# A two-layer graph network: the layer's last clear moved behind its stores, and one more tile in three laps of each layer made by matmul

## The chip, the cores and the metric

The kernel runs on one core of a Trainium2 chip. The metric is the device time of one execution in microseconds (us); less is better. TensorE is called PE here (PEld for its weight loads), VectorE DVE, ScalarE ACT, GpSimd POOL, and SyncE SP, which computes nothing and issues DMAs.

## The reference

There are 3125 nodes with 128 features, and 50000 edges, sorted by their destination node. Each edge has a source, a destination, one of four types and a weight. A layer takes the source's row for every edge, multiplies it with the matrix of the edge's type, scales it and adds it into the destination's row.

```python
def _rgcn_conv(x, src, dst, edge_type, edge_weight, W, root, bias):
    xj = x[src]
    m = jnp.zeros((xj.shape[0], W.shape[2]), dtype=x.dtype)
    for r in range(W.shape[0]):
        mask = (edge_type == r).astype(x.dtype)[:, None]
        m = m + mask * (xj @ W[r])
    m = m * edge_weight[:, None]
    out = jax.ops.segment_sum(m, dst, num_segments=x.shape[0])
    return out + x @ root + bias
...
ew = (edge_weight - edge_weight.min()) / (edge_weight.max() - edge_weight.min() + 1e-08)
h = jax.nn.relu(_rgcn_conv(h, src, dst, edge_type, ew, W1, root1, b1))
h = _rgcn_conv(h, src, dst, edge_type, ew, W2, root2, b2)
```

The input h of the first layer is relu(layernorm(x)), and the result is x + h.

## The kernel before

**Tiles, groups, laps.** The edges lie in tiles of 128, one edge to a partition. Four tiles are a group, and four groups (slots s = 0 to 3) are a lap of 16 tiles; a layer (l = 0, 1) has 24 laps and two more groups at its end. A pair of tiles shares a window of 24 destination nodes. The sums are taken before the matrices are applied: a tile's 128 source rows stand in `gathered`, `select` holds for each edge its weight in the column of its destination and type, and PE multiplies the two into `window_ps` (L995, `sum_group` L1010). DVE adds each window into `sums` (`add_window` L732), which holds four sums for each node. When a block of 128 nodes is complete, PE multiplies its sums with the four matrices (`relations` L1093) and adds the root term; ACT (layer 0) or DVE (layer 1) makes the new rows from it.

**Where a tile's rows come from.** Most come by an indirect DMA that POOL issues, one for each tile (`gather_tile` L412, issue at L414). POOL's program is nothing but these issues in order, with a wait for a free slot ahead of each group (`slot_free` L418): the windows of the group that used the slot a lap ago must be summed. The last tile (k = 3) of slots 1, 2 and 3 is made by PE: it multiplies a one-hot matrix of the sources with all 3125 rows, which stand in SBUF as two parts (`parts`). So a lap has 13 gathers instead of 16; this begins in lap 2 of layer 0 and in lap 0 of layer 1. In a few laps the last tile of slot 0 (laps 4, 8, 12, 16, 20, 24) comes row by row on SP's DMA queue, and the third tile of slot 0 (laps 8, 13, 18, 24) row by row on ACT's queue.

**A tile by matmul.** ACT copies the sources of the three tiles side by side (`place_cols` L499); PE turns them so that they lie along the free axis (`spread_sources` L1045, into `sources_ps`); DVE compares them with the node numbers of 13 blocks (a long piece) or of 12 (a short one) and so builds half of a one-hot matrix (`build_piece` L753, at L764); PE multiplies a piece with the parts, one matmul of 256 columns to a block, 25 in the two halves (`gather_piece` L1036, at L1040); DVE adds the two parts into the tile (`join_parts` L769, at L775). A lap has six pieces, q = 0 to 5. `source_onehot` holds one long and one short piece, so DVE builds a piece only when PE is done with the one of the same half before it.

**The order.** Each engine's order is written out by hand, in DVE's `lap_of_groups` (L912) and PE's (L1124): the pieces 0 to 2 of a lap are multiplied at the end of the lap before, around the group of slot 3; pieces 3 and 4 follow the group of slot 0, and piece 5 that of slot 1. DVE builds pieces 0 to 4 of a lap in the lap before. PE's program runs on one queue, so a piece that is not built holds up what stands behind it.

**The boundary.** SP stores each new block (`store_block` L364), and behind each fourth block of layer 0 clears the sums of these four blocks with a 1 MB DMA from a tile of zeros (L371): the layer after adds into the same `sums`. The last clear, behind block 23, is issued ahead of the last store, that of block 24 (L386). POOL begins the gathers of layer 1 when all 25 stores have landed (L438). DVE waits for all six clears ahead of the first join of layer 1 (L895); SP then goes on with the row fetches.

Of the kernel before, what the change touches and what calls it, by code (L numbers as in the profile page):

```python
# [28 lines left out]
P = 128  # L29
N_NODES = 3125  # L30
N_EDGES = 50000
F = 128
R = 4
BLOCKS = -(-N_NODES // P)
NODES = BLOCKS * P
GROUP = 4
# [16 lines left out]
PIECES = len(MATMUL_SLOTS) * len(HALVES)  # L53
PARTS = 2
# [16 lines left out]
def gnn_kernel(nc, x_rows, x_blocks, src, rowwise_src, act_row_src, dst, window_base, edge_type, edge_weight, constants,  # L71
# [11 lines left out]
    with ctx:  # L83
# [54 lines left out]
        source_cols = sb("source_cols", [P, len(MATMUL_SLOTS)])  # L138
# [137 lines left out]
        def by_matmul(l, lap, s):  # L276
            return s in MATMUL_SLOTS and matmul_lap(l, lap)

        def piece_number(l, lap, q):

            return (lap - MATMUL_FROM[l]) * PIECES + q

        def matmul_number(l, lap, s):

            return (lap - MATMUL_FROM[l]) * len(MATMUL_SLOTS) + MATMUL_SLOTS.index(s)
# [12 lines left out]
        def rowwise_so_far(l, lap):  # L298
            return sum(before <= lap for before in ROWWISE_LAPS[l] + ACT_ROW_LAPS)
# [26 lines left out]
        def _(sp):  # L326
# [36 lines left out]

            def store_block(l, fin, b):  # L364
# [3 lines left out]
                if fin is regular_finish[0] and (b + 1) % CLEARED_BLOCKS == 0:  # L368

                    first = b + 1 - CLEARED_BLOCKS  # L370
                    sp.dma_start(sums_of[:, :, first * P:(b + 1) * P],  # L371
                                 zeros[:, None, 0:CLEARED_BLOCKS * P].to_broadcast([P, R, CLEARED_BLOCKS * P])
                                 ).then_inc(fin["sums_released"], 16)

            def store(l, fin):
# [10 lines left out]
                sp.dma_start(goes[LAST * P:N_NODES, :], made[0:LAST_NODES, LAST * F:]).then_inc(fin["stored"], 16)  # L386
                flag = flag_value(sp) if fin is regular_finish[l] else None
# [75 lines left out]
        def _(act):  # L463
# [35 lines left out]
            def place_cols(l, lap):  # L499
# [6 lines left out]
                nc.scalar.copy(source_cols[:, :], tiles[:, MATMUL_SLOTS[0]:, GROUP - 1]  # L506
# [138 lines left out]
        def _(dve):  # L645
# [107 lines left out]
            def build_piece(l, lap, q):  # L753
# [5 lines left out]
                k, blocks = q // len(HALVES), HALVES[q % len(HALVES)]  # L759
                if q == 0:  # L760
# [4 lines left out]
                                        sources_ps[:, None, k * P:(k + 1) * P].to_broadcast([P, count, P]),  # L765
# [3 lines left out]
            def join_parts(l, lap, s):  # L769

                dve.wait_ge(matmul_gathered[l], (matmul_number(l, lap, s) + 1) * len(HALVES))
                if not is_static(lap) or lap > 0:
# [3 lines left out]
                                        in_=gather_ps[MATMUL_SLOTS.index(s)][:, 0:PARTS * F].rearrange("p (q f) -> p f q", f=F),  # L776
# [108 lines left out]
            for l in range(2):  # L885
# [26 lines left out]
                def lap_of_groups(lap):  # L912
# [8 lines left out]
                    piece(lap + 1, 0)  # L921
                    join(lap, 3)
                    piece(lap + 1, 1)
# [12 lines left out]
                    piece(lap + 1, 2)  # L936
                    piece(lap + 1, 3)
# [315 lines left out]
```

## Time and profile before

| | us |
|---|---|
| median of 3 runs | 806.15 (805.7 to 806.48) |
| profiled execution, its own time | 805.43 |
| its span, first to last instruction | 803.6 |
| POOL: gathers, busy and "issue" between them | 574.9 + 180.9 |
| PE / weight loads / DVE / ACT busy | 723.2 / 699.2 / 669.4 / 572.3 |
| granted TensorE clock, mean | 0.993 |

The profile is one execution, recorded by instruction; its time is the span and what lies around it. A line such as L414 is the line of the kernel that issued an instruction. The idle time before an instruction is put down to whatever released it: another engine's instruction, a DMA that landed, or "issue" where no wait is seen. The chain of waits follows the last instruction back through these releasers. Matmuls overlap, so a run of them is read from its start to the start of the next work, not from the sum of their durations.

### The profile page before, as it was taken

The numbers are of one execution on the slowest core, as the hardware profiler recorded it, in microseconds if no ns is written. First come the engines' busy times: TensorE is split into PE (matmuls) and PEld (weight loads), VectorE is DVE, ScalarE is ACT, GpSimd is POOL, SyncE is SP. The second block draws the span as 40 slices with busy tenths as digits, with TensorE's granted clock in tenths as the row PEclk, the third lists the DMA queues.
The fourth block names the chain that finished last, engine by engine and source line by source line (L and its number), as shares of the span: only waits on it lengthen the run. The fifth ranks groups of instructions, "written<-read, shape, count | busy, mean of one in ns | idle before, by whom it ended". The sixth has DMA issues, their size and how long they took to land.

```text
span 803.6 us, 21993 instructions
## 1 busy us (share of the span) xinstructions
PE 723.2 (90%) x5829; PEld 699.2 (87%) x5829; DVE 669.4 (83%) x1023; ACT 572.3 (71%) x1731; POOL 593.5 (74%) x631
## 2 busy tenths in 40 slices
PE   0489999999999989999978899899889989989997
PEld 0489899989999979999868899889889989889886
DVE  7878888988998879889368888889889888879982
ACT  7787777777877758778377677667767767758661
POOL 7777777777777777777647777777777777777774
PEclk9999999999999999999989999999999999999999
DMA  7422232232232232232222222222222222222221
GB/s 239 127 54 60 61 115 59 62 112 59 63 112 62 60 110 60 62 111 60 57 88 55 58 59 60 59 63 62 59 62 60 59 60 62 59 59 60 63 60 46
DMA packets 41292, 58.67 MB, mean 73 GB/s; under 512 B 13788, under 2 KB 27088, under 8 KB 41168
## 3 DMA queue, kind: packets, MB, share of 16 engines
q0 software_dynamic: 19968, 40.93, 19.5%
q1 hardware_dynamic: 19008, 15.60, 6.2%
q8 instruction: 47, 0.77, 0.4%
q10 hardware_dynamic: 2192, 0.73, 0.4%
q14 instruction: 77, 0.63, 0.3%
HBM read 46.08 MB, written 4.84 MB: 63 GB/s over the span
## 4 chain that ended last, share of the span: by engine, by line
POOL 42%; PE 22%; issue 18%; DVE 7%; SPq 5%; DMA 4%; ACT 1%; DVEq 0%; POOLq 0%
POOL gathered L414 42%; PE gather_ps L1040 9%; PE window_ps L995 6%; SPq L304 4%; DVE source_onehot L764 3%; DMA gathered<-rows,src_sb 3%; PE edge_ps L1040 2%; PE block_ps L1095 2%; SPq L307 1%; ACT h_rows L478 1%; PE block_ps L1075 1%; PE block_ps L1107 1%; DMA rows<-h_rows 1%; PE block_ps L1073 1%; DVE gathered L775 1%
## 5 line engine op out<-in xcount | busy, mean ns | idle before, releaser
L414 POOL DMA_INDIRECT gathered<-rows,src_sb x608 | 574.9, 946 | 196.2 <-issue 180.9
L764 DVE TENSOR_TENSOR source_onehot<-other_block_ps,constants_sb 128x1664 fp32r<-128x1664 f32 (+1 forms) x276 | 497.9, 1818 | 19.9 <-PE edge_ps L1040 13.7
L533 ACT ACTIVATE select<-constants_sb,key 128x96 f32<-128x96 f32 x766 | 224.9, 364 | 152.3 <-PE window_ps L995 132.5
L541 ACT ACTIVATE select<-select,weight,minus_weight 128x96 f32<-128x96 f32 x766 | 298.0, 457 | 30.9 <-issue 5.4
L1040 PE MATMUL gather_ps<-parts,source_onehot 128*128 128x256 f32 x2300 | 311.7, 290 | 1.1 <-DVE source_onehot L764 1.1
L1040 PEld LDWEIGHTS gather_ps<-parts,source_onehot 128*128 128x128 f32 x2300 | 286.4, 193 | 2.2 <-DVE source_onehot L764 2.2
L995 PE MATMUL window_ps<-select,gathered 128*128 128x96 f32 x1492 | 201.0, 277 | 37.1 <-DMA gathered<-rows,src_sb 30.3
L995 PEld LDWEIGHTS window_ps<-select,gathered 128*128 128x128 f32 x1492 | 185.0, 194 | 47.5 <-issue 27.4
L1040 PE MATMUL edge_ps<-parts,source_onehot 128*128 128x256 f32 x1150 | 158.0, 292 | 6.5 <-DVE parts L783 5.1
L740 DVE TENSOR_TENSOR sums<-sums,window_ps 128x96 f32 x392 | 98.4, 251 | 77.2 <-PE window_ps L995 52.0
L1040 PEld LDWEIGHTS edge_ps<-parts,source_onehot 128*128 128x128 f32 x1150 | 145.4, 195 | 11.3 <-DVE parts L783 5.6
L775 DVE TENSOR_REDUCE gathered<-gather_ps 128x128 f32<-128x256 f32 x92 | 38.6, 420 | 27.4 <-PE gather_ps L1040 26.7
L1095 PE MATMUL block_ps<-W_sb,sums 128*128 128x128 f32 x368 | 48.6, 275 | 0.0
L1095 PEld LDWEIGHTS block_ps<-W_sb,sums 128*128 128x128 f32 x368 | 44.8, 192 | 0.0
L1055 PE MATMUL other_block_ps<-constants_sb,source_cols 128*128 128x128 f32 x138 | 23.8, 282 | 0.1
L1075 PE MATMUL block_ps<-root_sb,block_cols 128*128 128x128 f32 x92 | 20.2, 300 | 0.0
L775 DVE TENSOR_REDUCE gathered<-edge_ps 128x128 f32<-128x256 f32 x46 | 19.2, 418 | 0.0
L408 POOL DMA_INDIRECT h_rows<-x_rows,src_sb x16 | 15.4, 963 | 5.0 <-issue 4.6
L995 PE MATMUL window_ps<-select,h_rows 128*128 128x96 f32 x32 | 7.4, 428 | 12.9 <-DVE select L851 7.3
L995 PEld LDWEIGHTS window_ps<-select,h_rows 128*128 128x128 f32 x32 | 7.0, 331 | 13.2 <-DVE select L851 7.4
L565 ACT ACTIVATE h_rows<-block_ps 128x128 f32<-128x128 f32 x23 | 6.3, 274 | 14.4 <-PE block_ps L1095 14.2
L1075 PEld LDWEIGHTS block_ps<-root_sb,block_cols 128*128 128x128 f32 x92 | 14.0, 190 | 2.8
(92 smaller groups left out, 216.5 us busy)
## 6 DMA issues: line engine op xcount, KB each, us to landing
rowwise_rows<-rows SPq DMA_DIRECT2D x1536, 0.5 KB
act_rows<-rows ACTq DMA_DIRECT2D x1024, 0.5 KB
gathered<-rows,src_sb POOLq DMA_INDIRECT x608, 2.6
sums<-zeros SPq DMA_DIRECT2D x6, 1024.0 KB
x_sb<-x_blocks SPq DMA_DIRECT2D x5, 320.0 KB, 5.7
rows<-h_rows SPq DMA_DIRECT2D x5, 320.0 KB, 2.7
rows<-h_rows SPq DMA_DIRECT2D x24, 64.0 KB
out_rows<-h_rows SPq DMA_DIRECT2D x24, 64.0 KB
```

The lines of the kernel that those rows point to most:

```text
L304: eng.dma_start(table[p:p + 1, buffer, :].bitcast(mybir.dt.uint8), row).then_inc(done, 16)
L414: nc.gpsimd.indirect_dma_start(out=gathered[:, s, k, :], out_offset=None, in_=rows[l], in_offset=bass.IndirectOffsetOnAxis(ap=src_sb[:, t: ...
L533: last = nc.scalar.activation(select[:, s, k, :], numbers[:, 0:COLS], ACT.Abs, bias=key[:, ds(g * GROUP + k, 1)], scale=-1.0)
L541: last = nc.scalar.activation(select[:, s, k, :], select[:, s, k, :], ACT.Relu, bias=weight[:, ds(g * GROUP + k, 1)], scale=minus_weight[: ...
L740: nc.vector.tensor_tensor(its_sums, its_sums, window_ps[s % 2][:, j * COLS:(j + 1) * COLS] .rearrange("p (r n) -> p r n", r=R), ALU.add).t ...
L764: nc.vector.tensor_tensor(source_onehot[:, blocks, :], sources_ps[:, None, k * P:(k + 1) * P].to_broadcast([P, count, P]), node_id[:, bloc ...
L775: nc.vector.tensor_reduce(out=gathered[:, s, GROUP - 1, :], in_=gather_ps[MATMUL_SLOTS.index(s)][:, 0:PARTS * F].rearrange("p (q f) -> p f ...
L995: return nc.tensor.matmul(window_ps[s % 2][:, j * COLS:(j + 1) * COLS], gathered[:, s, k, :] if rows_of is None else rows_of, select[:, s, ...
L1040: last = nc.tensor.matmul(gather_ps[q // len(HALVES)][:, 0:PARTS * F], source_onehot[:, b, :], parts[l][:, b, :, :].rearrange("p q f -> p ...
L1055: last = nc.tensor.transpose(sources_ps[:, k * P:(k + 1) * P], source_cols[:, k:k + 1].to_broadcast([P, P]), identity[:, :])
L1075: nc.tensor.matmul(product[:, 0:F], block_cols[:, :], root_sb[l][:, :], start=(l == 1), stop=False).then_inc(fin["rooted"], 1)
L1095: last = nc.tensor.matmul(product[:, 0:F], sums_of[:, r, b * P:(b + 1) * P], W_sb[l][:, r * F:(r + 1) * F], start=False, stop=(r == R - 1))
```

## The change

In three laps of each layer (5, 10, 15 and 3, 7, 11) the last tile of slot 0 is made by PE as well, so POOL issues 12 gathers there instead of 13. Such a lap has eight pieces, numbered from -2; the pieces -2, -1 and 0 come ahead of the group of slot 3 in the lap before, and 1 and 2 behind it; DVE joins the tile of slot 0 still in the lap before. Its product uses the bank of slot 2. ACT copies the sources of four tiles in every lap; PE turns the fourth only in these laps. The counts that PE waits for follow from that; `piece_number` and `matmul_number` become sums over the laps before. At the boundary SP issues the last clear of layer 0 behind the last store and behind a wait for all stores.

```diff
+EXTRA_LAPS = ((5, 10, 15), (3, 7, 11))
...
-        source_cols = sb("source_cols", [P, len(MATMUL_SLOTS)])
+        source_cols = sb("source_cols", [P, SLOTS])
...
         def by_matmul(l, lap, s):
-            return s in MATMUL_SLOTS and matmul_lap(l, lap)
+            return s in MATMUL_SLOTS and matmul_lap(l, lap) or s == 0 and lap in EXTRA_LAPS[l]
+
+        def slots_by_matmul(l, lap):
+            return range(SLOTS) if lap in EXTRA_LAPS[l] else MATMUL_SLOTS
+
+        def first_piece(l, lap):
+
+            return -len(HALVES) if lap in EXTRA_LAPS[l] else 0
+
+        def product_bank(s):
+
+            return MATMUL_SLOTS.index(s) if s in MATMUL_SLOTS else 1
...
+            def clear_sums(fin, b):
+
+                first = b + 1 - CLEARED_BLOCKS
+                sp.dma_start(sums_of[:, :, first * P:(b + 1) * P],
+                             zeros[:, None, 0:CLEARED_BLOCKS * P].to_broadcast([P, R, CLEARED_BLOCKS * P])
+                             ).then_inc(fin["sums_released"], 16)
+
             def store_block(l, fin, b):
...
-                if fin is regular_finish[0] and (b + 1) % CLEARED_BLOCKS == 0:
-
-                    first = b + 1 - CLEARED_BLOCKS
-                    sp.dma_start(sums_of[:, :, first * P:(b + 1) * P],
-                                 zeros[:, None, 0:CLEARED_BLOCKS * P].to_broadcast([P, R, CLEARED_BLOCKS * P])
-                                 ).then_inc(fin["sums_released"], 16)
+                if fin is regular_finish[0] and (b + 1) % CLEARED_BLOCKS == 0 and b + 1 < LAST:
+                    clear_sums(fin, b)
...
                 sp.dma_start(goes[LAST * P:N_NODES, :], made[0:LAST_NODES, LAST * F:]).then_inc(fin["stored"], 16)
+                if fin is regular_finish[0]:
+
+                    sp.wait_ge(fin["stored"], 16 * BLOCKS)
+                    clear_sums(fin, LAST - 1)
...
-                nc.scalar.copy(source_cols[:, :], tiles[:, MATMUL_SLOTS[0]:, GROUP - 1]
+                nc.scalar.copy(source_cols[:, :], tiles[:, :, GROUP - 1]
...
-                                        in_=gather_ps[MATMUL_SLOTS.index(s)][:, 0:PARTS * F].rearrange("p (q f) -> p f q", f=F),
+                                        in_=gather_ps[product_bank(s)][:, 0:PARTS * F].rearrange("p (q f) -> p f q", f=F),
...
-                    piece(lap + 1, 0)
+                    ahead = first_piece(l, lap + 1) if lap + 1 < LAPS else 0
+                    piece(lap + 1, ahead)
                     join(lap, 3)
-                    piece(lap + 1, 1)
+                    piece(lap + 1, ahead + 1)
...
-                    piece(lap + 1, 2)
-                    piece(lap + 1, 3)
-                    add_windows(l, g + 2, 2)
-                    first_split(g + 2)
-                    add_window(l, g + 3, 3, 0)
+                    if ahead < 0:
+
+                        piece(lap + 1, 0)
+                        join(lap + 1, 0)
+                        piece(lap + 1, 1)
+                        add_windows(l, g + 2, 2)
+                        piece(lap + 1, 2)
+                        add_window(l, g + 3, 3, 0)
+                        piece(lap + 1, 3)
+                    else:
+                        piece(lap + 1, 2)
+                        piece(lap + 1, 3)
+                        add_windows(l, g + 2, 2)
+                        first_split(g + 2)
+                        add_window(l, g + 3, 3, 0)
...
+                elif s == 0:
+                    fetched = GROUP * (turn + 1 - started) - rowwise_so_far(l, turn)
+                    pe.wait_ge(rows_gathered[l][s], 16 * fetched)
+                    if by_matmul(l, turn, s):
+                        pe.wait_ge(matmul_rows_ready[l], matmul_number(l, turn, s) + 1)
...
-                for k in range(len(MATMUL_SLOTS)):
-                    last = nc.tensor.transpose(sources_ps[:, k * P:(k + 1) * P],
-                                               source_cols[:, k:k + 1].to_broadcast([P, P]), identity[:, :])
+                for s in slots_by_matmul(l, lap):
+                    last = nc.tensor.transpose(sources_ps[:, s * P:(s + 1) * P],
+                                               source_cols[:, s:s + 1].to_broadcast([P, P]), identity[:, :])
...
-                    piece(lap + 1, 0)
-                    piece(lap + 1, 1)
+                    for q in range(first_piece(l, lap + 1), 2 if first_piece(l, lap + 1) == 0 else 1):
+                        piece(lap + 1, q)
                     sum_group(l, lap * SLOTS + 3, 3, lap)
-                    piece(lap + 1, 2)
+                    for q in range(2 if first_piece(l, lap + 1) == 0 else 1, 3):
+                        piece(lap + 1, q)
```

## Rows read from the trace of the kernel before

**Rows 1.** Part 1 of the page: busy time, share and instructions of each engine.

```profile
PE 723.2 (90%) x5829; PEld 699.2 (87%) x5829; DVE 669.4 (83%) x1023; ACT 572.3 (71%) x1731; POOL 593.5 (74%) x631
```

**Rows 2.** Part 5 of the page: group, count, busy us, mean ns, idle before.

```profile
L414 POOL DMA_INDIRECT gathered<-rows,src_sb x608 | 574.9, 946 | 196.2 <-issue 180.9
```

**Rows 3.** Waits of POOL, whole span: total us, times, longest.

```profile
POOL gathered L414 <- DMA rows<-h_rows: 11.0, 1, 11.0
POOL gathered L414 <- PE window_ps L995: 4.3, 14, 0.3
```

**Rows 4.** Chain of waits, first layer, one lap: start, length, what.

```profile
119.03 3.01 PE gather_ps L1040 x25
...
125.60 1.68 DVE source_onehot L764
...
134.05 3.01 PE gather_ps L1040 x25
```

**Rows 5.** Busy time of each engine in one lap of either layer.

```profile
119.03:134.05 15.02, 14.96 (x126) 14.50 (x125) 13.61 (x20) 12.01 (x39) 11.36 (x13) 1.00 0.27 71
...
543.80:558.30 14.50, 14.43 (x123) 14.19 (x122) 13.35 (x20) 11.05 (x35) 10.84 (x13) 1.00 0.23 59
```

**Rows 6.** Waits of PE, first layer from lap 4 on (89 to 404 us).

```profile
PE window_ps L995 <- DMA gathered<-rows,src_sb: 6.6, 8, 2.8
```

**Rows 7.** Waits of PE in the second layer (404 to 803 us).

```profile
PE window_ps L995 <- DMA gathered<-rows,src_sb: 23.7, 27, 2.5
```

**Rows 8.** Timeline of the boundary between the layers: start, length, engine, work.

```profile
403.29 0.62 SPq L371 DMA_DIRECT2D sums<-zeros  x1
...
404.02 0.41 SPq L386 DMA_DIRECT2D rows<-h_rows  x1
...
409.56 0.94 POOL L414 DMA_INDIRECT gathered<-rows,src_sb  x1 [10.97 <-DMA rows<-h_rows]
...
413.56 1.89 DVE L764 TENSOR_TENSOR source_onehot<-other_block_ps,constants_sb 128x1664 fp32r<-128x1664 f32 x1 [0.24 <-PE gather_ps L1040]
```

**Rows 9.** Lines L386 and L396: durations in ns, first and last start.

```profile
L386 SPq DMA_DIRECT2D out_rows<-h_rows x1: 258/258/258, 800.4 to 800.4; - x1
...
L396 SPq COMPARE_BRANCH  x2: 45/49/53, 409.3 to 802.8; - x2
```

**Rows 10.** Chain of waits, lap 17 of the first layer.

```profile
288.90 6.13 DMA gathered<-rows,src_sb
```

**Rows 11.** Part 6 of the page: gathers, count, median us from issue to landing.

```profile
gathered<-rows,src_sb POOLq DMA_INDIRECT x608, 2.6
```

**Rows 12.** Timeline of PE and DVE in lap 6 of the first layer.

```profile
122.76 0.51 PE L1055 MATMUL other_block_ps<-constants_sb,source_cols 128*128 128x128 f32 x3
...
123.38 1.89 DVE L764 TENSOR_TENSOR source_onehot<-other_block_ps,constants_sb 128x1664 fp32r<-128x1664 f32 x1
125.19 0.41 DVE L775 TENSOR_REDUCE gathered<-gather_ps 128x128 f32<-128x256 f32 x1
125.52 1.75 DVE L764 TENSOR_TENSOR source_onehot<-other_block_ps,constants_sb 128x1536 fp32r<-128x1536 f32 x1
...
133.97 0.42 DVE L775 TENSOR_REDUCE gathered<-edge_ps 128x128 f32<-128x256 f32 x1
```

**Rows 13.** Waits of PE, first layer, laps 5 to 14 (104 to 257.5 us).

```profile
PE window_ps L995 <- DMA gathered<-rows,src_sb: 2.0, 3, 1.1
```

**Rows 14.** Timeline of PE and POOL, first group of laps 15 and 16.

```profile
256.70 1.10 PE L995 MATMUL window_ps<-select,gathered 128*128 128x96 f32 x8 [0.49 <-DMA gathered<-rows,src_sb]
...
266.43 0.94 POOL L414 DMA_INDIRECT gathered<-rows,src_sb  x1 [0.30 <-issue]
```

**Rows 15.** Timeline of SP around two clears in the first layer.

```profile
172.33 0.62 SPq L371 DMA_DIRECT2D sums<-zeros  x1
...
288.68 0.63 SPq L371 DMA_DIRECT2D sums<-zeros  x1
```

More of the change, by code:

```diff
@@ L276, in by_matmul @@
         def by_matmul(l, lap, s):
-            return s in MATMUL_SLOTS and matmul_lap(l, lap)
+            return s in MATMUL_SLOTS and matmul_lap(l, lap) or s == 0 and lap in EXTRA_LAPS[l]
[5 more added lines that the diff above has]
+            return MATMUL_SLOTS.index(s) if s in MATMUL_SLOTS else 1
         def piece_number(l, lap, q):
-            return (lap - MATMUL_FROM[l]) * PIECES + q
+            earlier = [PIECES - first_piece(l, before) for before in range(MATMUL_FROM[l], lap)]
+            return sum(earlier) + q - first_piece(l, lap)
         def matmul_number(l, lap, s):
-            return (lap - MATMUL_FROM[l]) * len(MATMUL_SLOTS) + MATMUL_SLOTS.index(s)
+            earlier = [len(slots_by_matmul(l, before)) for before in range(MATMUL_FROM[l], lap)]
+            return sum(earlier) + list(slots_by_matmul(l, lap)).index(s)
         def raw_groups(l):
@@ L298, in rowwise_so_far @@
         def rowwise_so_far(l, lap):
-            return sum(before <= lap for before in ROWWISE_LAPS[l] + ACT_ROW_LAPS)
+            return sum(before <= lap for before in ROWWISE_LAPS[l] + ACT_ROW_LAPS + EXTRA_LAPS[l])
         def fetch_row(eng, l, start, table, buffer, p, done):
@@ L758, in build_piece @@
                     dve.wait_ge(matmul_gathered[l], before + 1)
-                k, blocks = q // len(HALVES), HALVES[q % len(HALVES)]
-                if q == 0:
+                s, blocks = q // len(HALVES) + 1, HALVES[q % len(HALVES)]
+                if q == first_piece(l, lap):
                     dve.wait_ge(sources_spread[l], lap - MATMUL_FROM[l] + 1)
@@ L764, in build_piece @@
                 nc.vector.tensor_tensor(source_onehot[:, blocks, :],
-                                        sources_ps[:, None, k * P:(k + 1) * P].to_broadcast([P, count, P]),
+                                        sources_ps[:, None, s * P:(s + 1) * P].to_broadcast([P, count, P]),
                                         node_id[:, blocks, None].to_broadcast([P, count, P]),
@@ L1020, in sum_group @@
                 else:
-                    fetched = GROUP * (turn + 1 - started) - (rowwise_so_far(l, turn) if s == 0 else 0)
+                    fetched = GROUP * (turn + 1 - started)
                     pe.wait_ge(rows_gathered[l][s], 16 * fetched)
@@ L1039, in gather_piece @@
                 for b in range(BLOCKS)[HALVES[q % len(HALVES)]]:
-                    last = nc.tensor.matmul(gather_ps[q // len(HALVES)][:, 0:PARTS * F], source_onehot[:, b, :],
+                    last = nc.tensor.matmul(gather_ps[product_bank(q // len(HALVES) + 1)][:, 0:PARTS * F], source_onehot[:, b, :],
                                             parts[l][:, b, :, :].rearrange("p q f -> p (q f)"),
@@ L1050, in spread_sources @@
                 if not is_static(lap) or lap > MATMUL_FROM[l]:
-                    pe.wait_ge(onehot_ready[l], piece_number(l, lap, 0))
+                    pe.wait_ge(onehot_ready[l], piece_number(l, lap, first_piece(l, lap)))
                 elif l == 1:
                     pe.wait_ge(regular_finish[0]["staged"], BLOCKS - 1)
-                for k in range(len(MATMUL_SLOTS)):
-                    last = nc.tensor.transpose(sources_ps[:, k * P:(k + 1) * P],
-                                               source_cols[:, k:k + 1].to_broadcast([P, P]), identity[:, :])
+                for s in slots_by_matmul(l, lap):
+                    last = nc.tensor.transpose(sources_ps[:, s * P:(s + 1) * P],
+                                               source_cols[:, s:s + 1].to_broadcast([P, P]), identity[:, :])
                 last.then_inc(sources_spread[l], 1)
```

## The prediction

> **What bounds the kernel now.** I read the page from its first part down, then asked the trace stage by stage. PE is busy 90% of the span and POOL 74% [rows 1], so the shares of the whole don't name the bound. The costliest group and the waits of POOL say more: 608 gathers of 0.95 us each with 181 us of "issue" before them, 0.30 each, so one gather costs 1.25 us [rows 2]; and POOL waits for nothing else but the layer boundary (11.0 us) and 14 slot waits no longer than the usual 0.3 [rows 3]. So POOL issues back to back in both layers: a lap of 13 gathers is 16.2 us, of 12 it is 15.0, of 11 it is 13.7.
>
> But the first layer has a second bound. The chain of waits passes the run of 25 matmuls that opens a lap at 119.03 and again at 134.05, through PE and DVE alone [rows 4]; the laps before and after repeat this at 89.00, 104.01 and 149.06, 15.01 or 15.02 us each time. In such a lap PE is busy 14.96 of 15.02 us and DVE 13.61 [rows 5]: DVE builds a piece, PE multiplies it, and each waits for the other. So in this layer PE trails POOL after its late start and catches up only slowly. From lap 4 to the layer's end PE waits for gathers 8 times, 6.6 us in all, 2.8 the longest [rows 6]. That is all the room this layer has for more PE work. In the second layer the same waits are 23.7 us in 27 times [rows 7], and a lap that PE filled took 14.50 us [rows 5]: there POOL alone is the bound.
>
> At the boundary SP issues the 1 MB clear at 403.29 and the last store behind it at 404.02; POOL starts again at 409.56, released by that store [rows 8]. SP's own branch behind the same wait stands at 409.3. In the second layer, which has no clears, that store is issued at 800.4 and the branch follows at 802.8 [rows 9].
>
> **The change, part by part.** The sum is made against the profiled execution, 805.4 us (span 803.6), which lies 0.7 under the median of the runs, 806.15.
>
> *Last clear behind the stores.* From store to release it is 5.3 us now (404.0 to 409.3) and 2.4 us where no clear is ahead (800.4 to 802.8) [rows 8, 9]: minus 2.9 us for POOL's restart. Bounds: nothing, if it is not the clear that holds the store; minus 3.7, if the store landed in 1.6 us. I take 2.9, the same instruction measured. SP then issues the clear behind its wait; queued behind that on SP are the flag's read and the row fetches for lap 4, four laps ahead of their use. DVE waits for the clear before its first join, but stands behind pieces that end at 415.45 (413.56 + 1.89 [rows 8]), 6 us after the stores are down now and 9 after they are down then; store and clear together took 5.3 to 6.0 us, so the wait costs nothing, and without that cover it would be an us or two of DVE in a stretch where POOL is the bound. The first gathers run beside the clear: one that ran beside an earlier clear landed after 6.1 us [rows 10], where 2.6 is the median [rows 11]. That can make the first group up to 3.5 us late for PE, not for POOL, which issues on; PE repays it as below.
>
> *Six gathers less.* 3 x 1.25 = 3.7 us of POOL's time in each layer, if POOL still never waits.
>
> *What PE and DVE take over.* Each of the six laps gets 25 more matmuls, one more transpose, two more pieces and a join. PE: a run of 25 is 3.01 us [rows 4], a transpose 0.17 (0.51 for three [rows 12]): 3.2 us. DVE: from the first piece of a lap to the next lap's first join (123.38 to 133.97) it works without a gap over 0.2 [rows 12]; a long piece adds 1.81 there (123.38 to 125.19), a join 0.33 (125.19 to 125.52), a short piece 1.75 less the same overlap of 0.08, so 1.67: 3.8 us. Followed through in the new order with these durations, PE's waits move: the third piece of its run is ready 0.7 us after PE is free, the fifth 0.5 us after, against 0.3 us of such waiting in the lap as it is. PE ends the lap 4.0 us later, DVE 3.7 to 3.8. Bounds: 3.2 (PE's work alone) and 4.4 (PE's work with both waits in full). I take 4.0, from the hand-off.
>
> *First layer.* Laps 5, 10 and 15 put PE back by 3 x 4.0 = 12.0 us. Of that the waits for gathers can repay 6.6 [rows 6], as PE comes later and POOL does not. What remains at the end of the layer, where PE's last windows and products set the end, is plus 5.4 us; by the bounds 9.6 - 6.6 = plus 3.0, and 13.2 - 6.6 = plus 6.6. POOL's 3.7 us come to nothing here: before lap 16 PE has met 2.0 us of those waits [rows 13] and is 12.0 - 2.0 = 10.0 late; from the window that frees a slot (256.70 + 1.10) to POOL's first gather into it (266.43) are only 8.6 us [rows 14]. So POOL starts to wait for slots, 1.4 + 3.7 = about 5 us in all, and ends the layer 1.4 later than now, still 4.0 earlier against PE.
>
> The Trainium skill (Perfetto Trace Analysis, Identifying the Most-Contended Engine) holds matmul busy time for a poor measure of TensorE's headroom and weight-load busy time for a good one; weight loads fill 14.50 of the 15.02 us [rows 5], so by that rule half a us of every lap would be free, and the sum would be the third rival's.
>
> *Second layer.* Each of laps 3, 7 and 11 puts PE back by 4.0, less the half us that a lap of 12 gathers leaves (15.0 against 14.5); a full lap repays 16.2 - 14.5 = 1.7. The debt is highest after lap 11, near 6 us, under the 8.6 of the slots, and gone by lap 17. POOL never waits: minus 3.7 us.
>
> The copy of four columns for three, and the product in another bank, cost nothing: ACT is not on the chain in these laps [rows 4].
>
> *Sum:* 5.4 - 2.9 - 3.7 = minus 1.2 us: 804.2 for a profiled execution, **804.9** for the median. About 0.2%, 1.6 us, can be told from no change: under 804.5 is faster, over 807.8 slower. The forecast lies inside, 0.4 from the edge.
>
> **The rivals.**
> *PE's work alone counts.* DVE's extra steps fit in, 3.2 us a lap: first layer plus 3.0, total minus 3.6, 802.5. For it: DVE is busy 1.4 us less than PE in a lap [rows 5]. Against: DVE has no gap where the pieces are added [rows 12].
> *The boundary gives nothing.* The store is slow for another reason, or the clear beside the first gathers takes back what it gave: plus 1.7, 807.9. Against: the same store in 2.4 us. That the change does not do what it says is no case of its own: the loop of gathers counts the tile out, and POOL waits on the stores alone.
> *PE has room in every lap.* 0.5 us (15.02 less 14.50 [rows 5]) x 18 laps from 5 to 22 = 9 us repay the 5.4 and leave POOL the bound: minus 3.7 in each layer and minus 2.9, total minus 10.3, 795.9. Against: four laps of 15.01 to 15.02 with no wait for rows in them [rows 4]; with room they would have been shorter.
> *Slower: the clears' hits come back.* PE's two longest waits in the first layer, 2.8 [rows 6] and 1.1 [rows 13], follow the clears of 288.68 and 172.33 [rows 15]. A clear goes out when PE's block is staged, so it moves along with PE, and POOL, held at its slots, moves too. If the rows land as late against PE as now, 3.9 of the 6.6 us are not repaid: plus 9.3 in the first layer, total plus 2.7, 808.9. It decides from the point where POOL's lead over PE in lap 17 is under the 3.5 us by which a clear delays a gather. Against: PE is then some 8 us later against POOL than now (10.0 - 1.4).
>
> **How the numbers follow.** Forecast 0.55, with 803 to 807 its own range; PE alone 0.16; boundary 0.09; room 0.08; clears 0.12. Faster: 0.22 of the forecast's 0.55, 0.15 of PE alone, all of room: 0.45. Slower: 0.10 of clears, 0.02 of the boundary, 0.01 of the forecast: 0.13. Same: the rest, 0.42. The range, 801.0 to 807.9, holds the forecast, PE alone and half of the boundary's case; it leaves out room and clears.
>
> **What would show each step.** POOL x602, 0.30 us before each; at the boundary POOL's release 2.4 us after the last store's issue; the second layer's gathers 3.7 us shorter in all. In the first layer the laps that build the extra tile take 19.0 us, their neighbours 15.0; PE's waits for gathers there go to near nothing, and POOL's waits on windows rise by some 5 us. I am wrong if that layer ends earlier than now, if those laps are nearer 18 or 20 us, or if PE still waits for gathers beside clears.

## The result and the profile after

The change takes the median from 806.36 to 804.33 us (22 runs of each): a ratio of 0.9977, with a 95% interval of 0.9971 to 0.9983, or 1.4 to 2.3 us less. The forecast was 1.2 less. The profiled execution took 803.76 us, its span 802.0, against 805.43 and 803.6 before.

The shares of the page come first, then the gathers' row (its columns as in rows 2).

```profile
PE 739.1 (92%) x5985; PEld 715.7 (89%) x5985; DVE 688.9 (86%) x1041; ACT 571.3 (71%) x1731; POOL 588.5 (73%) x625
...
PE 45%; DVE 20%; issue 14%; POOL 11%; SPq 5%; DMA 2%; ACT 1%; DVEq 1%
...
L435 POOL DMA_INDIRECT gathered<-rows,src_sb x602 | 570.0, 947 | 199.7 <-issue 177.9
```

Six gathers are gone, and PE has 156 matmuls more (6 x 26). The second line is the page's chain of work that ended last: POOL and its issues have a quarter of it, PE and DVE two thirds. In the kernel before, the same line gave POOL and its issues 60%:

```profile
POOL 42%; PE 22%; issue 18%; DVE 7%; SPq 5%; DMA 4%; ACT 1%; DVEq 0%; POOLq 0%
```

**Boundary.** The timeline of SP and POOL (start, length, work, idle time before):

```profile
408.85 0.26 SPq L403 DMA_DIRECT2D rows<-h_rows  x1
411.25 0.62 SPq L381 DMA_DIRECT2D sums<-zeros  x1
...
411.49 0.94 POOL L435 DMA_INDIRECT gathered<-rows,src_sb  x1 [10.15 <-DMA rows<-h_rows]
```

From the last store's issue to POOL's restart it is 2.64 us, where it was 5.54 (404.02 to 409.56 [rows 8]). The same two rows give the first layer's balance: its last store goes out 4.83 us later than before (408.85 against 404.02). POOL's last gather of the layer ends at 411.49 - 10.15 = 401.34; before it was 409.56 - 10.97 = 398.59, so POOL is 2.75 late.

**A lap with the extra tile.** The chain of waits from 89 to 125 us, first layer (start, length, what), lap 5's extra tile being made in the lap that begins at 88.93:

```profile
88.93 3.02 PE gather_ps L1077 x25
...
97.64 1.47 DVE source_onehot L785
...
99.77 1.67 DVE source_onehot L785
...
101.99 1.81 DVE source_onehot L785
103.84 1.81 PE gather_ps L1077 x13
...
108.25 3.01 PE gather_ps L1077 x25
```

It is 19.32 us from one run of 25 to the next (88.93 to 108.25). The laps behind it are again 15.0, as the chain from 120 to 140 us shows (its second run is cut off by the end of this window):

```profile
123.27 3.01 PE gather_ps L1077 x25
...
138.28 1.81 PE gather_ps L1077 x15
```

The run that stood at 119.03 [rows 4] stands at 123.27: one such lap puts PE 4.24 us back. Between 97.6 and 103.8 the chain goes through three pieces of DVE, one behind the other. That is the hand-off: PE waits there for what DVE builds.

The tiles of laps 10 and 15 are made in the laps that begin at 168.76 and 248.85 (the chain from 165 to 192 and from 245 to 272 us):

```profile
168.76 3.01 PE gather_ps L1077 x25
...
188.06 3.01 PE gather_ps L1077 x25
...
248.85 3.01 PE gather_ps L1077 x25
...
257.19 0.48 DVE regular L731
...
268.75 3.01 PE gather_ps L1077 x25
```

The first takes 19.30 us. The second takes 19.90: in it DVE has one more small step to do (L731, part of the check on the edges), and it stands in the chain between two pieces. An ordinary lap with such a step takes 15.51 (218.33 to 233.84). PE's timeline shows the longest wait of either kind of lap:

```profile
99.50 1.82 PE L1077 MATMUL edge_ps<-parts,source_onehot 128*128 128x256 f32 x13 [0.46 <-DVE source_onehot L785]
...
260.01 1.82 PE L1077 MATMUL edge_ps<-parts,source_onehot 128*128 128x256 f32 x13 [1.07 <-DVE source_onehot L785]
```

**Who waits.** The waits of POOL in the first layer (84 to 402 us) and of PE in the first (89 to 409) and second layer (409 to 802): total us, times, longest.

```profile
POOL gathered L435 <- issue: 73.5, 241, 0.3
POOL gathered L435 <- PE window_ps L1027: 8.6, 8, 2.6
```

```profile
PE edge_ps L1077 <- DVE source_onehot L785: 2.2, 4, 1.1
PE gather_ps L1077 <- DVE source_onehot L785: 1.5, 7, 0.3
...
PE window_ps L1027 <- DMA gathered<-rows,src_sb: 10.9, 11, 2.1
```

In the first layer PE's waits for gathers are gone (6.6 in 8 before [rows 6]) and POOL waits for slots instead (4.3 in 14 in the whole of before [rows 3], none longer than an ordinary issue). In the second layer PE's waits for gathers fall from 23.7 to 10.9 us [rows 7]: PE has less room there, but still room.

**Second layer.** The last gather of the timeline, before and then after:

```profile
794.22 0.94 POOL L414 DMA_INDIRECT gathered<-rows,src_sb  x1 [0.31 <-issue]
```

```profile
792.79 0.94 POOL L435 DMA_INDIRECT gathered<-rows,src_sb  x1 [0.30 <-issue]
```

From POOL's restart to its last gather it is 381.30 us (411.49 to 792.79), and was 384.66 (409.56 to 794.22): 3.36 less.

### The profile page after: what moved, and what is told of

Its sections match the earlier page's. It is cut to its first block, busy times and chain, and to the rows that moved or that the text cites. A ratio compares the mean times of both kernels' runs of the same rounds, so it can differ in the third digit from the quotient of the medians.

```text
span 802.0 us, 22329 instructions
## 1 busy us (share of the span) xinstructions
PE 739.1 (92%) x5985; PEld 715.7 (89%) x5985; DVE 688.9 (86%) x1041; ACT 571.3 (71%) x1731; POOL 588.5 (73%) x625
## 4 chain that ended last, share of the span: by engine, by line
PE 45%; DVE 20%; issue 14%; POOL 11%; SPq 5%; DMA 2%; ACT 1%; DVEq 1%
PE gather_ps L1077 20%; DVE source_onehot L785 13%; PE window_ps L1027 11%; POOL gathered L435 11%; PE edge_ps L1077 5%; SPq L318 4%; PE block_ps L1132 4%; DVE gathered L796 2%; DVE sums L761 2%; PE block_ps L1112 1%; SPq L321 1%; DMA gathered<-rows,src_sb 1%; PE block_ps L1110 1%; PE block_ps L1144 1%; ACT h_rows L499 1%
## 5 line engine op out<-in xcount | busy, mean ns | idle before, releaser
L785 DVE TENSOR_TENSOR source_onehot<-other_block_ps,constants_sb 128x1664 fp32r<-128x1664 f32 (+1 forms) x288 | 519.8, 1816 | 17.5 <-PE edge_ps L1077 9.1
L1077 PE MATMUL gather_ps<-parts,source_onehot 128*128 128x256 f32 x2450 | 329.6, 288 | 2.4 <-DVE source_onehot L785 2.1
L1077 PEld LDWEIGHTS gather_ps<-parts,source_onehot 128*128 128x128 f32 x2450 | 302.1, 191 | 5.3 <-DVE source_onehot L785 4.9
L1027 PE MATMUL window_ps<-select,gathered 128*128 128x96 f32 x1492 | 198.2, 275 | 13.0 <-DMA gathered<-rows,src_sb 10.9
L1077 PE MATMUL edge_ps<-parts,source_onehot 128*128 128x256 f32 x1150 | 162.7, 294 | 10.9 <-DVE parts L804 5.1
L796 DVE TENSOR_REDUCE gathered<-gather_ps 128x128 f32<-128x256 f32 x98 | 41.0, 418 | 20.5 <-PE gather_ps L1077 20.5
```

The costliest lines, as they stand in the source:

```text
L785: nc.vector.tensor_tensor(source_onehot[:, blocks, :], sources_ps[:, None, s * P:(s + 1) * P].to_broadcast([P, count, P]), node_id[:, bloc ...
L796: nc.vector.tensor_reduce(out=gathered[:, s, GROUP - 1, :], in_=gather_ps[product_bank(s)][:, 0:PARTS * F].rearrange("p (q f) -> p f q", f=F),
L1027: return nc.tensor.matmul(window_ps[s % 2][:, j * COLS:(j + 1) * COLS], gathered[:, s, k, :] if rows_of is None else rows_of, select[:, s, ...
L1077: last = nc.tensor.matmul(gather_ps[product_bank(q // len(HALVES) + 1)][:, 0:PARTS * F], source_onehot[:, b, :], parts[l][:, b, :, :].rear ...
```

## The experiments

Each ran beside runs of the kernel before on the same chip. The edits are shown against the changed kernel.

| kernel | extra laps, first; second layer | median us | before | ratio, 95% interval |
|---|---|---|---|---|
| clear_alone | none; none | 802.38 | 805.52 | 0.9962 (0.9947 to 0.9976) |
| second_layer | none; 3, 7, 11 | 798.93 | 805.52 | 0.9921 (0.9904 to 0.9937) |
| first_layer | 5, 10, 15; none (clear as before) | 811.13 | 805.52 | 1.0069 (1.0052 to 1.0086) |
| five_laps | none; 2, 5, 7, 11, 17 | 798.46 | 805.52 | 0.9912 (0.9895 to 0.9928) |
| spread_laps | none; 3, 6, 11, 15, 19 | 798.79 | 805.61 | 0.9908 (0.9892 to 0.9925) |
| late_lap | 15; 3, 6, 11, 15, 19 | 796.37 | 805.61 | 0.9881 (0.9865 to 0.9898) |
| best | 15; 2, 6, 10, 14, 17 | 796.37 | 805.59 | 0.9887 (0.9871 to 0.9904) |
| clear_no_wait | as the change | 803.98 | 805.59 | 0.9979 (0.9970 to 0.9989) |
| small_builds | as the change | 802.79 | 805.61 | 0.9966 (0.9952 to 0.9981) |
| few_matmuls | as the change | 811.85 | 805.61 | 1.0079 (1.0061 to 1.0096) |
| pe_alone | as the change | 799.41 | 805.59 | 0.9926 (0.9910 to 0.9943) |
| moved_tiles | as the change | 801.49 | 805.46 | 0.9951 (0.9937 to 0.9965) |

### The three parts, each alone

```diff
-EXTRA_LAPS = ((5, 10, 15), (3, 7, 11))
+EXTRA_LAPS = ((), ())
```

> Only the last clear is moved; no extra tile in either layer. Theory (the store stood behind the clear): POOL's release 2.4 us after the last store's issue instead of 5.3, the first layer's end unmoved, the rest of the second layer unmoved behind it: 2.9 us less than before, some 803.5. Rival (the boundary gives nothing, the clear beside the first gathers takes it back): within 0.5 us of before, 806.4.

It gave 3.1 us. SP's and POOL's timeline:

```profile
404.27 0.26 SPq L403 DMA_DIRECT2D rows<-h_rows  x1
406.66 0.62 SPq L381 DMA_DIRECT2D sums<-zeros  x1
...
406.90 0.94 POOL L435 DMA_INDIRECT gathered<-rows,src_sb  x1 [8.14 <-DMA rows<-h_rows]
```

The restart is 2.63 us behind the store, as in the whole change, and nothing takes it back later.

```diff
-EXTRA_LAPS = ((5, 10, 15), (3, 7, 11))
+EXTRA_LAPS = ((), (3, 7, 11))
```

> The clear is moved, and the extra tile is made in laps 3, 7 and 11 of the second layer alone. Theory (three extra tiles cost the first layer about 5 us and save the second about 3.5): 2.9 + 3.5 = 6.4 us less than before, some 800.0, faster than the whole change. Rival (each extra tile pays for itself in either layer, and the gain of the change is spread over both): slower than the whole change, 805 to 806.

798.93: 3.45 under clear_alone, and 6.6 under the kernel before. So the second layer's three tiles and the clear are both paid out in full (from POOL's restart to its last gather it is 381.01 us, 3.65 under before), and this kernel is 4.5 us faster than the whole change (0.9921 against 0.9977). POOL's waits from 404 us on:

```profile
POOL gathered L435 <- PE window_ps L1027: 2.1, 7, 0.3
```

Seven waits, none longer than the 0.3 of an issue: the forecast's "POOL never waits" holds in this layer.

```diff
-EXTRA_LAPS = ((5, 10, 15), (3, 7, 11))
+EXTRA_LAPS = ((5, 10, 15), ())
...
-                if fin is regular_finish[0] and (b + 1) % CLEARED_BLOCKS == 0 and b + 1 < LAST:
+                if fin is regular_finish[0] and (b + 1) % CLEARED_BLOCKS == 0:
...
-                if fin is regular_finish[0]:
-
-                    sp.wait_ge(fin["stored"], 16 * BLOCKS)
-                    clear_sums(fin, LAST - 1)
```

> The last clear stands where it was, and the extra tile is made in laps 5, 10 and 15 of the first layer alone. Theory: PE 4.0 to 4.2 us later in each of these laps, 6.6 to 7.3 of the 12 repaid by waits for gathers that go to nothing: about 5 us more than before, some 811. Rival (POOL stays the bound of the first layer): 3.7 us less, 802.7.

Slower by 5.6 us (4.2 to 6.9 by the interval). Its last store is issued at 408.79, 4.77 behind before, and POOL waits for slots as in the whole change:

```profile
POOL gathered L431 <- PE window_ps L1023: 8.7, 8, 2.6
```

The three parts make -3.1 - 3.45 + 5.6 = -1.0 against -2.0 measured for all of them; the intervals of the parts, over 1 us each, cover the difference. The loss is the first layer's alone.

### How many laps the second layer takes

```diff
-EXTRA_LAPS = ((5, 10, 15), (3, 7, 11))
+EXTRA_LAPS = ((), (2, 5, 7, 11, 17))
```

> The clear is moved; the extra tile is made in laps 2, 5, 7, 11 and 17 of the second layer, nothing extra in the first. Theory: POOL alone bounds the second layer, 1.15 to 1.25 us for each gather left out, as long as PE's debt (3.6 a lap, repaid 1.7 in a full lap, highest near 8 us after lap 8) stays under the 8.6 us of the slots and is repaid by lap 23: 2.9 + 5 x 1.2 = 8.9 us less than before, some 797.5. Rival (the second layer too runs out of room on PE after three tiles): no faster than with three, 800 or more, and POOL waits for windows in the second layer.

Only 0.5 us under second_layer, with intervals that overlap: no gain is seen. POOL's waits from 404 us on, and the two longest in its timeline:

```profile
POOL gathered L435 <- PE window_ps L1027: 5.7, 10, 2.0
...
532.25 0.94 POOL L435 DMA_INDIRECT gathered<-rows,src_sb  x1 [1.27 <-PE window_ps L1027]
536.42 0.94 POOL L435 DMA_INDIRECT gathered<-rows,src_sb  x1 [1.97 <-PE window_ps L1027]
```

Both long waits fall in lap 8, behind the extra laps 5 and 7, which stand close, and POOL gives back both gathers: from its restart to its last gather it is 381.66 us (406.36 to 788.02), with three laps 381.01 (406.36 to 787.37). The expectation (8.9 us less, 7.1 came) missed: it put the highest debt near 8 us, just under the 8.6 of the slots. The rival, that PE runs out of room, had the waits of POOL right.

```diff
+EXTRA_LAPS = ((), (3, 6, 11, 15, 19))
```

> The clear is moved; five extra tiles in the second layer, in laps 3, 6, 11, 15 and 19 instead of 2, 5, 7, 11 and 17, none in the first. Theory (PE's debt must stay under the 8.6 us of the slots): the debt is 6.1 us at its highest (after lap 19), POOL waits for no window over 0.3 us and keeps 5 x 1.25 us: 9 us less than before, 2 less than with the five laps before. Rival (five tiles are too many for PE wherever they are): the same as with the five laps before, 7 us less than before.

798.79: further apart, the long waits of lap 8 are gone (the longest is 1.1, late in the layer), and the median is no better. So the theory missed and the rival held. POOL's span of the second layer did shorten more (406.81 to 786.58, 379.77 us), but PE's did not. From POOL's restart to the run of 25 that opens PE's last lap it is 368.42 us here (775.23), 367.64 in five_laps (774.00) and 367.07 in second_layer (773.43). PE's waits for gathers from 660 us on, in second_layer and then here:

```profile
PE window_ps L1027 <- DMA gathered<-rows,src_sb: 6.7, 9, 1.0
```

```profile
PE window_ps L1027 <- DMA gathered<-rows,src_sb: 0.5, 1, 0.5
```

With three extra laps PE waits for POOL again by then. Here it waits once, in the layer's last groups (787.67), so what POOL won meets a PE that is later. That is where the gain went. (The profiled execution took 800.99, the longest of its four: from 790.1 to 793.5 its granted clock was 0.51.)

```diff
+EXTRA_LAPS = ((15,), (3, 6, 11, 15, 19))
```

> As the one with laps 3, 6, 11, 15 and 19 of the second layer, and one extra tile in lap 15 of the first layer. Theory (in the first layer a tile pays only where later waits for gathers repay it: some 6 us of them lie behind lap 15 in the whole change, 4.6 in the kernel before): the 4.2 us are repaid and POOL's 1.25 us are kept in part: 0.5 to 1.25 us less than without it. Rival (any extra tile in the first layer costs, as PE is its bound): 1 to 4 us more than without it.

One lap of the first layer as well, but a late one, gives another 2.4 us, more than the 0.5 to 1.25 expected. Lap 15 lies just ahead of PE's long wait for gathers of lap 17 (2.8 us [rows 6]), so PE's extra work goes where PE stood idle (its waits for gathers in the first layer are 1.3 us in one here, for 6.6 [rows 6] and 5.5 in five_laps), and POOL saves its gather: the last store is issued at 402.39, where it is 403.71 to 404.27 in the five kernels without an extra lap in this layer. That is 1.3 to 1.9 of the 2.4; the rest was not looked for.

```diff
+EXTRA_LAPS = ((15,), (2, 6, 10, 14, 17))
```

> The clear is moved; one extra tile in lap 15 of the first layer, five in laps 2, 6, 10, 14 and 17 of the second. Theory: PE's debt in the second layer is 7 us at its highest and repaid by lap 23, while with lap 19 as the last PE ended 0.9 us late: 10 us less than before. Rival (the place of the five laps does not matter): as with the late lap, 9.2 us less than before, or 7 less, as with the first five, which had a lap 17 too.

The same median as late_lap: 9.2 us less than before, as the rival had it, and not 10. Between these two choices of five laps no difference is seen; in both PE's waits for gathers from 660 us on are next to nothing (none, and 0.2 in one). These two are the fastest versions found, 1.1 to 1.2% under the kernel before and some 0.9% under the change.

### What holds the store

```diff
                 if fin is regular_finish[0]:
 
-                    sp.wait_ge(fin["stored"], 16 * BLOCKS)
                     clear_sums(fin, LAST - 1)
```

> The whole change, but SP issues the last clear right behind the last store, without the wait for all stores. Theory (the store was held because it stood behind the clear in the queue; what stands behind the store does not hold it): POOL's release again about 2.4 us after the store's issue, the time of the whole change within 0.3 us. Rival (store and clear share the transfer whatever their order): release up to 5.3 us after the issue, up to 2.9 us more than the whole change.

SP's and POOL's timeline:

```profile
408.96 0.26 SPq L403 DMA_DIRECT2D rows<-h_rows  x1
409.26 0.62 SPq L381 DMA_DIRECT2D sums<-zeros  x1
...
411.59 0.95 POOL L434 DMA_INDIRECT gathered<-rows,src_sb  x1 [9.99 <-DMA rows<-h_rows]
```

The clear goes out 0.3 us behind the store, and POOL still restarts 2.63 us after the store. So it was the clear's place ahead of the store on SP's queue that cost 2.9 us; the change's wait isn't needed for this gain. The core's DMA traffic is 31 GB/s from 408.96 to 410.0 and 241 from 410.0 to 411.6, so the clear's bytes come late and lie beside a part of the store's time at most. What a store loses beside a clear in full flow is not shown.

### What an extra lap costs PE

```diff
+                if s == 0:
+                    blocks = slice(blocks.start, blocks.start + 1)
                 count = blocks.stop - blocks.start
```

> The whole change, but DVE builds only the first block of each of the two extra pieces (the other blocks of that one-hot matrix keep older contents, so the rows of the six extra tiles are not those of their sources); PE still multiplies all 25 blocks. DVE's extra work falls from 3.8 us a lap to about 0.8. Theory (the hand-off of DVE and PE sets 4.0 to 4.2 us a lap): a lap with the extra tile costs PE its own 3.2 us, the first layer ends some 2.5 us earlier than in the whole change, at plus 2 to 2.5 us against before; total some 4.5 us less than before. Rival (PE's own work sets the lap): the time of the whole change, 2 us less than before.

Faster than the change by 0.9 us only (the two intervals overlap), where the theory had 2.5. DVE's timeline:

```profile
95.43 0.28 DVE L787 TENSOR_TENSOR source_onehot<-other_block_ps,constants_sb 128x128 fp32r<-128x128 f32 x1
...
97.64 1.89 DVE L787 TENSOR_TENSOR source_onehot<-other_block_ps,constants_sb 128x1664 fp32r<-128x1664 f32 x1 [1.57 <-PE gather_ps L1079]
99.45 0.42 DVE L798 TENSOR_REDUCE gathered<-gather_ps 128x128 f32<-128x256 f32 x1
```

DVE is done with the small piece in 0.28 us and, after two short operations, stands 1.57 us, until PE has read the long half of `source_onehot`. The next full piece begins at 97.64, as in the change. In the chain of waits the lap takes 19.07 us (89.27 to 108.34) and the next 15.01 (to 123.35), so it still costs 4.06. The lap ahead of lap 15 takes 19.07 too (248.69 to 267.76), where it was 19.90. So the wait runs both ways: PE for a piece, and DVE for the half buffer that PE holds.

```diff
-                for b in range(BLOCKS)[HALVES[q % len(HALVES)]]:
+                for b in (range(BLOCKS)[HALVES[q % len(HALVES)]] if q >= 0 else (0 if q % len(HALVES) == 0 else BLOCKS - 1,)):
```

> The whole change, but PE multiplies only one block of each of the two extra pieces (2 matmuls instead of 25, so 23 blocks are left out of the rows of the six extra tiles); DVE builds all of them. PE's extra work falls from 3.2 us a lap to about 0.5. Theory (hand-off): DVE alone still costs 3.7 to 3.8 us a lap, the first layer ends 0.5 to 1.5 us earlier than in the whole change; total 2.5 to 3.5 us less than before. Rival (PE's own work sets the lap): the extra laps are nearly free, the first layer follows POOL and gains up to 3.7 us, total 8 us or more less than before.

Theory and rival both missed: with 23 matmuls less in each extra lap it is 6.2 us slower than before. PE's timeline, and its granted clock (PEclk) in three stretches:

```profile
97.49 0.38 PE L1077 MATMUL gather_ps<-parts,source_onehot 128*128 128x256 f32 x1 [1.48 <-DVE source_onehot L785]
99.66 2.84 PE L1077 MATMUL edge_ps<-parts,source_onehot 128*128 128x256 f32 x13 [1.78 <-DVE source_onehot L785]
```

```profile
95.60:100.10 4.50, 1.23 (x8) 0.84 (x7) 4.50 (x7) 3.21 (x11) 3.28 (x5) 0.99 0.17 49
100.20:103.40 3.20, 3.20 (x17) 3.20 (x17) 2.68 (x4) 0.00 (x0) 2.59 (x3) 0.50 0.33 88
103.60:107.00 3.40, 3.40 (x29) 3.27 (x29) 2.62 (x3) 2.78 (x8) 2.22 (x3) 1.00 0.15 43
```

PE waits 1.48 and 1.78 us for DVE, and then the granted clock is at 0.50, the lower of its two levels (1.2 GHz), for about 3 us: the run of 13 takes 2.84 us instead of the 1.82 it takes in the change (at 99.50). A stretch at 0.50 comes again at each of the six extra laps, up to twice as long (260.6 to 267.0, for one). So the kernel doesn't measure the hand-off, but it shows that DVE alone fills this part of the lap: 4.50 of 4.50 us busy with PE at 1.23.

```diff
+        unused = sb("unused", [P, 12])
...
+                if first_piece(l, lap) < 0 and 0 <= q < len(HALVES):
+                    before -= len(HALVES)
...
+                if q < 0:
+                    which = (l * 3 + EXTRA_LAPS[l].index(lap)) * 2 + q + 2
+                    nc.vector.memset(unused[:, which:which + 1], 0.0).then_inc(onehot_ready[l], 1)
+                    return
...
-                    last = nc.tensor.matmul(gather_ps[product_bank(q // len(HALVES) + 1)][:, 0:PARTS * F], source_onehot[:, b, :],
+                    last = nc.tensor.matmul(gather_ps[product_bank(q // len(HALVES) + 1)][:, 0:PARTS * F], source_onehot[:, b, :] if q >= 0 else parts[l][:, b, 0, :],
```

> The whole change, but the two extra pieces need no building and no buffer: PE multiplies their 25 blocks with the node rows themselves in place of a one-hot matrix, DVE only sets a number aside in each of their places and builds the pieces 0 and 1 without waiting for them (the rows of the six extra tiles are then not those of their sources). Theory (the 4.0 to 4.2 us are a hand-off through two half buffers, in either direction; that is why the small builds took off so little): with the buffer out of the way a lap costs PE its own 3.2 us, the first layer ends 2 to 2.5 us earlier than in the whole change, total 4 to 4.5 us less than before. Rival (PE's own work is 4 us): as with the small builds, 2.8 us less than before.

6.2 us under before, more than expected. The chain of waits:

```profile
88.94 2.88 PE gather_ps L1084 x25
...
107.51 2.89 PE gather_ps L1084 x25
...
122.45 2.88 PE gather_ps L1084 x25
```

The extra lap takes 18.57 us, the next 14.94: 3.63 more, where it is 19.32 - 15.02 = 4.30 in the change. PE still waits for a piece in this lap, as its timeline shows:

```profile
103.15 1.77 PE L1084 MATMUL gather_ps<-parts,source_onehot 128*128 128x256 f32 x13 [0.67 <-DVE source_onehot L792]
```

So 3.63 is not yet PE's own work alone. And a run of 25 takes 2.88 us here instead of 3.01, and does so in lap 4, ahead of any extra lap. What the kernel leaves out can't do that. One thing else differs: the scratch tile, which moves every buffer allocated behind it by 48 bytes.

```diff
         ones = sb("ones", [P, P])
+        unused = sb("unused", [P, 12])
         source_cols = sb("source_cols", [P, SLOTS])
```

> The changed kernel with nothing added but the scratch tile of 12 columns (48 bytes on each partition) that pe_alone has, never written or read here; every buffer allocated behind it, source_onehot, gathered, select and parts among them, lies 48 bytes further on. In pe_alone the runs of 25 matmuls took 2.88 us, where they take 3.01 to 3.02 in the kernel before and after, already in lap 4 of the first layer (88.94), ahead of every extra lap, and its laps were 14.94 where they are 15.01; so something besides the missing builds differs there. Theory A, the place of the buffers in SBUF: the runs of 25 take 2.88 here too, the first layer's laps 14.94, so over laps 4 to 22 its end comes 1 to 1.5 us earlier than in the changed kernel, and the time is 802.8 to 803.6 of a before of 805.6 (ratio 0.9965 to 0.9975). Theory B, it came of what pe_alone leaves out (the builds of the extra pieces, the waits of the pieces behind them): the runs of 25 take 3.01 and the time is that of the changed kernel, ratio 0.9977 (803.7 of 805.6).

Theory A, with a larger gain than it expected: 0.9951 against 0.9977, or 2.1 us under the change. The chain of waits:

```profile
109.98 2.89 PE gather_ps L1078 x25
...
124.88 2.89 PE gather_ps L1078 x25
```

A lap of 14.90 us and a run of 2.89, with the very work of the change and the granted clock at 1.00 in this lap as in that of 15.02. Nor is it the chip: clear_no_wait ran on that of pe_alone, and its runs of 25 take 3.01 (123.38). So pe_alone has two gains in it: 2.1 us from the place of the buffers, and 2.0 (0.9951 against 0.9926) from a shorter hand-off. Its laps give some 2.6 in the first layer: that of lap 10 takes 18.58 us (167.72 to 186.30) where moved_tiles takes 19.22 (170.04 to 189.26), that of lap 15 18.58 (246.60 to 265.18) for 19.86 (249.56 to 269.42), and lap 5 is put at the 0.64 of lap 10, as moved_tiles had a granted clock of 0.50 there (89.6 to 93.0). The intervals of both ratios are over 1 us wide, so these are sizes to a us.

## Why the prediction held, and where it didn't

**Boundary, minus 2.9: held.** 2.90 by the rows, 3.1 alone. The cover held too: DVE's first join of the second layer waits for no clear. The late first group did not come: PE's first window starts 6.49 us after POOL's restart (417.98) without a wait for its rows, and was at 6.43 (415.99) after one of 2.46.

**Second layer, minus 3.7: held, at 3.36** for POOL (3.65 in second_layer). In this layer POOL doesn't wait for more than an issue when PE makes three tiles. For three laps the prediction had the debt stay under the 8.6 us of the slots and be gone by lap 17. With five laps neither holds: POOL waits for slots where laps 5 and 7 stand close (five_laps), and the debt lasts into PE's last lap (spread_laps).

**First layer, plus 5.4: right in kind, two terms mis-sized.** A lap was put at 4.0 us. Laps 5 and 10 cost 4.30 and 4.28 (19.32 and 19.30 less 15.02), lap 15 some 4.4 (19.90 less 15.51). So the forecast lap of 19.0 took 19.3 twice, and the third lies nearer the 20 that the prediction named as a sign of being wrong: it had not counted DVE's extra step there. The three cost some 13.0, and 4.83 were left, so 8.2 were repaid, not 6.6. The waits for gathers gave all their 6.6; each of those 8 windows also ran 1.10 us from its start, where one that hasn't waited takes 0.87 in the chain of waits, and 8 x 0.23 = 1.8 us of that went with them. This second part is worked out from rows, no run took it apart. The 6.6 is also the sum of one execution: with the same first layer it is 5.5 in five_laps, 4.7 in spread_laps, 3.1 in second_layer and 2.2 in clear_alone (the last three have a stretch at a granted clock of 0.50 in this layer), while their last stores go out within 0.6 us of each other. POOL ended the layer 2.75 later and not 1.4: the laps cost more, and the slots' waits came to 8.6 us where the forecast had about 5 on top of 4.3 that were no longer than an issue.

**The hand-off: half a picture.** The step had PE wait 0.7 us for the third piece and 0.5 for the fifth. The timeline shows waits at these two pieces, 0.46 and 0.20 us in laps 5 and 10, and 1.07 and 0.20 in lap 15. But small_builds shows that DVE also waits for PE's half buffer, so that shortening one side alone moves the end little. PE's own work was put at 3.2 us from rows 4 and 12; by that some 1.1 of the 4.3 are the hand-off, an estimate, as no run took it away whole: pe_alone shortened it by 0.64 us in lap 10 and 1.28 in lap 15, and PE still waits 0.67 there.

**The sum.** Plus 4.8, minus 2.9, minus 3.4 is minus 1.5, and the profiled executions differ by 1.67; the medians by 2.0. The forecast had minus 1.2. That it came so near is in part luck: in the first layer a cost that was 1.0 too low and a repayment that was 1.6 too low went against each other.

**The rivals.** PE's work alone at 3.2: no, 4.3. The boundary giving nothing: no, by clear_alone. The clears' hits coming back: no, PE doesn't wait for gathers in the first layer any more, with the clears where PE's later blocks put them. PE having room in every lap: the laps between the extra ones are 15.01 and 15.02 us as before, with no wait for rows in them, so they don't repay 0.5 each. Taken as the prediction took it, the rule of the Trainium skill (Perfetto Trace Analysis, Identifying the Most-Contended Engine) that weight-load time and not matmul time shows TensorE's headroom is not borne out by this trace: 14.50 of 15.02 us of weight loads [rows 5] left no half us to use. What shortened a lap, by 0.1 us, was the place of the buffers.

## What to carry to other kernels

Ask of each stage alone which engine bounds it, and move work only from that engine: the same three tiles gain 3.4 us where POOL is the bound and lose about 5 where PE is, and only a measurement by stage shows that one half of a change hides the other. Work given to an engine that trails is free only where that engine waits anyway, and only while its debt stays under what the buffers cover and is repaid before the stage ends: put it ahead of a wait. Spreading it further apart took POOL's long waits away and gained nothing here, as PE then came late to the layer's end. A small transfer on which the next stage starts goes on its queue ahead of a large one that has time.

## What the runs showed of the hardware

- A 26.5 KB store issued behind a 1 MB clear on the same queue released POOL after 5.54 us, 2.64 with the clear behind it, and 2.63 when the clear was sent 0.3 us after it, without a wait: the order on the queue counted.
- Buffers 48 bytes further on in SBUF made a run of 25 matmuls 2.89 us instead of 3.01, and the kernel 2.1 us faster. Which of the moved buffers it is, and what place is best, stays open; it was not tried together with the best choice of laps.
- With 23 matmuls left out of a lap PE stopped for 1.48 and 1.78 us, and behind these stops its granted clock was 0.50 for some 3 us, the lower level of 1.2 GHz. The like came at all six such laps, and the kernel was 6.2 us slower than before: doing less work on PE made it slower.
